# Feed-forward norm of a four-layer graph network: scaling and residual in one VectorE operation, with new lane orders

**Trace summary.** How to read it: one execution, slowest core, us unless ns; L and a number is a source line. 1 busy time by engine, 2 the same in 40 slices (tenths; PEclk the granted TensorE clock), 3 DMA queues, 4 the chain that set the end, 5 groups by cost and what they waited for, 6 DMA issues and landing times.

```text
span 580.0 us, 11804 instructions; the slowest of 8 cores (576.5 to 580.0 us)
## 1 busy us (share of the span) xinstructions
PE 515.1 (89%) x4170; PEld 425.9 (73%) x4170; DVE 443.2 (76%) x1619; ACT 369.0 (64%) x1086; POOL 182.5 (31%) x171
## 2 busy tenths in 40 slices
PE   2899999998988789987989999999996989777997
PEld 1888797787856479765858887778874987556775
DVE  5577748579878887889887467687889897999563
ACT  2289767664376446866996855445793235993994
POOL 1030292407340241616033022553226452045000
PEclk9889999999999989999999999999999999597999
DMA  8920000000000100001000101000000000000001
GB/s 218 305 88 2 2 1 2 2 1 1 19 2 1 37 20 1 2 20 37 2 1 1 56 2 37 1 2 1 3 1 1 2 1 0 3 1 0 3 19 54
DMA packets 10657, 13.83 MB, mean 24 GB/s; under 512 B 992, under 2 KB 9312, under 8 KB 10592
## 3 DMA queue, kind: packets, MB, share of 16 engines
q1 hardware_dynamic: 10592, 13.03, 7.6%
HBM read 10.93 MB, written 2.10 MB: 22 GB/s over the span
## 4 chain that ended last, share of the span: by engine, by line
PE 36%; DVE 28%; issue 20%; ACT 8%; POOL 6%; DMA 1%; SPq 0%; DVEq 0%; POOLq 0%; ACTq 0%
PE bank L508 30%; ACT pr L471 4%; PE bank L607 4%; DVE z L791 3%; DVE st L775 3%; DVE pr L830 3%; ACT pT L478 2%; POOL rstd L349 2%; PE bank L549 1%; DMA cols_s<-cols 1%; DVE pr L895 1%; DVE mv L778 1%; DVE pT L849 1%; DVE hst L969 1%; DVE z L784 1%
## 5 line engine op out<-in xcount | busy, mean ns | idle before, releaser
L471 ACT ACTIVATE pr<-pr,nmax 128x256 f32<-128x256 f32 x320 | 159.5, 507 | 20.6 <-DVE nmax L830 15.7
L478 ACT ACTIVATE pT<-bank 128x512 f32<-128x512 f32 x160 | 92.5, 595 | 40.5 <-PE bank L607 39.9
L349 POOL TENSOR_TENSOR rstd<-var,power 128x2 f32<-128x2 f32 x48 | 35.0, 729 | 260.1 <-DVE var L780 259.8
L830 DVE CUSTOM_DVE_ANT_0 pr<-bank,mask 128x256 f32<-128x256 f32 x256 | 94.0, 419 | 22.8 <-PE bank L508 22.4
L607 PE MATMUL bank<-ident,pr 128*128 128x128 f32 x640 | 92.2, 281 | 9.3 <-DVE nmax L830 5.0
L607 PEld LDWEIGHTS bank<-ident,pr 128*128 128x128 f32 x640 | 72.5, 143 | 24.9 <-issue 10.2
L508 PE MATMUL bank<-qk 32*128 32x256 f32 x768 | 63.1, 303 | 7.7 <-ACT pT L478 3.6
L508 PEld LDWEIGHTS bank<-qk 32*128 32x128 f32 x768 | 51.7, 194 | 21.9 <-issue 6.4
L471 ACT ACTIVATION_READ_ACCUMULATOR pr<-pr,nmax 128x1 f32 x320 | 63.6, 199 | 0.0
L508 PE MATMUL bank<-w_s,pr 128*128 128x256 f32 x256 | 60.0, 385 | 0.0
L508 PE MATMUL bank<-qk,w_high 128*128 128x256 f32 x256 | 52.7, 295 | 3.0 <-DVE qk L799 2.9
(11 more groups left out here) (145 smaller groups left out, 1129.7 us busy)
## 6 DMA issues: line engine op xcount, KB each, us to landing
x<-x SPq DMA_DIRECT2D x8, 256.0 KB, 3.1
adji<-adj SPq DMA_DIRECT2D x8, 256.0 KB, 5.7
out<-x SPq DMA_DIRECT2D x8, 256.0 KB, 2.1
pT<-w SPq DMA_DIRECT2D x1, 1024.0 KB, 13.2
w_s<-w SPq DMA_DIRECT2D x1, 1024.0 KB, 11.1
pT<-wqkv SPq DMA_DIRECT2D x1, 768.0 KB, 7.5
rows_s<-rows SPq DMA_DIRECT2D x1, 768.0 KB, 10.9
pr<-wqkv SPq DMA_DIRECT2D x1, 768.0 KB, 11.8
```

What stands on the lines that cost most here:

```text
L349: nc.gpsimd.tensor_tensor(rstd[l][:], var[l][:], power[:, 0:NT], ALU.pow).then_inc(sem(l, s, "ln_rstd"), 1)
L471: nc.scalar.activation(pr[l][:, h % GROUP, t, :], pr[l][:, h % GROUP, t, :], ACT.Exp, scale=-1.0, bias=nmax[l][:, h, t:t + 1], accum_out=r ...
L478: nc.scalar.activation(pT[l][:, h % GROUP], b[h % 2][:], ACT.Copy).then_inc(sem(l, s, "pT_ready"), 1)
L830: V.tensor_tensor_reduce(pr[l][:, h % GROUP, t, :], b[h % 2][:, t, :], mask[l][:, t, :], -QSCALE, HUGE, ALU.add, ALU.min, nmax[l][:, h, t: ...
```

**Timings so far.**

| what | before |
|---|---|
| time, median of 3 runs | 597.6 us (582.69 to 605.78) |
| the profiled execution's own time | 581.8 us |
| its span on the slowest core | 580.0 us |
| TensorE (PE) busy | 515.1 us, 89% |
| VectorE (DVE) busy | 443.2 us, 76% |
| ScalarE (ACT) busy | 369.0 us, 64% |
| GpSimd (POOL) busy | 182.5 us, 31% |
| spans of the 8 cores | 576.5 to 580.0 us |
| mean granted TensorE clock, by core | 0.967 to 0.975 of full |

**Reference program.**

```python
# layer 0: attention and feed-forward, both with a norm after the residual
x1  = layernorm(h + attn(h, adj) @ Wo.T + bo, ln1_g, ln1_b)
ff  = relu(x1 @ W1.T + b1) @ W2.T + b2
out = layernorm(x1 + ff, ln2_g, ln2_b)      # (r2 - m) * rsqrt(v + EPS) * g + b
x   = x + out                               # the place of the change
# layer 1: messages averaged over the neighbours
# layer 2: four-head graph attention with edge types, a norm for each head
# layer 3: eight-head attention
```

**Patch.**

`add0` moves from GpSimd to VectorE. In place of two operations on 128 x 512 (z times rstd, then x plus z) there are two `scalar_tensor_tensor` on 128 x 256, one for each tile, which compute x = z * rstd + x. The statistics that follow wait for each tile by itself. The semaphore count of `z_scaled` goes, and `xa_ready` now counts two and sits on another semaphore of the lane. All five strings of `ORDER` are new: GpSimd has 136 steps in place of 144, VectorE 616 in place of 608, the others have as many as before. The strings of GpSimd, ScalarE and VectorE are left out below.

```diff
--- before.py
+++ after.py
@@ -80,11 +80,11 @@
 
 TAKES = {
     "sync": {"attn_add"},
-    "gpsimd": {"prepare", "resid", "add0", "stats", "scale", "types_mean"},
+    "gpsimd": {"prepare", "resid", "stats", "scale", "types_mean"},
     "scalar": {"prepare", "setup", "more", "relu", "v", "q", "k", "exp", "move", "spread", "carry", "ff1", "msg", "rows", "h2", "slope"},
     "tensor": {"setup", "adj_turn", "norm", "v", "q", "k", "scores", "turn", "weigh", "spread", "attn_out", "ff1", "ff2", "msg", "upd", "mean",
                "h2", "rows", "strips", "types_out"},
-    "vector": {"setup", "more", "stats", "scale", "relu", "masks", "v", "q", "k", "top", "recip", "normal", "attn_add", "ff1", "ff_add", "upd", "mean_add",
+    "vector": {"setup", "more", "add0", "stats", "scale", "relu", "masks", "v", "q", "k", "top", "recip", "normal", "attn_add", "ff1", "ff_add", "upd", "mean_add",
                "h2", "rows", "sum", "edges", "types_add", "types_mean", "types_gain", "types_end"},
 }
 
@@ -92,25 +92,25 @@
 LANE_STEPS = [(s, *step) for s in STEPS for step in STEPS[s]]
 
 ORDER = {
-    "sync": ("3210011022331032"),
...
-    "tensor": ("000011001210101020102010331200212012003110303002110223102110003010000223122311323021000013223130102032201031120110010002"
-        "303222212213101100020120100103001332002010202020131010111021223233320013331113132102211001012132011201331313010121101330"
-        "303003021100121121230031233121133123121200212012231233322032112323320230330110330322033020222331213301232012002122113212"
-        "312111320322323012311203113320301313133213012323232322132321103111013000020333333331222121310333032021323313031122330133"
-        "33223102122210120031333102131232303231033021320312230230213200220230232023232232"),
...
+    "sync": ("1210223130231030"),
...
+    "tensor": ("000011010101010201013122102323121303121132101012213102311320212203020120021212122012111212222212111122031313133121222301"
+        "012133111312003233203201201110213213113122112211231311310131131232220021013210211213312323201021201321021310231123212213"
+        "121011130313233232032120110021031133321123021302303032133022331032233120332033023010122002021020130013200321021233220022"
+        "203101030211302323031023230103301030023032303023300230012031133333023232322212000300333032002232323230232020200132230230"
+        "02032012323301022002001023133310130030330130130131030310031130031031030103030030"),
...
 }
 
 
@@ -122,7 +122,7 @@
     "A": {"x_loaded": 16, "adj_loaded": 16, "adjf_ready": 1, "adjT_psum": 1, "mask_ready": 1, **LN, "hb_ready": 2, "adj_float": 1, "xplus": 1,
           "q_high": 2, "q_low": 2, "k_high": 2, "k_low": 2, **HEADS_OF_8, "r1_ready": 1},
     "B": {**{n: 3 * k for n, k in LN.items()}, "zT_psum": 2, "hT_ready": 2, "hT_low": 2, "hm_ones": 1,
-          "r1n_ready": 2, "ff1_psum": 4, "ff_act": 6, "ff_dve": 2, "ff2_psum": 2, "r2_ready": 2, "z_scaled": 1, "xa_ready": 1,
+          "r1n_ready": 2, "ff1_psum": 4, "ff_act": 6, "ff_dve": 2, "ff2_psum": 2, "r2_ready": 2, "xa_ready": 2,
           "l1_psum": 2, "hm_ready": 1, "upd_ready": 1, "msg_psum": 2, "deg_step": 6, "msg_ready": 2, "xb_ready": 2},
     "C": {"beyond_col": 1, "beyond_flag": 1, "mask_again": 1, **{n: k for n, k in LN.items() if n != "hT_low"}, "count_psum": 1,
           "l2_psum": 2, "h2_ready": 2, "ends_ready": 2, "lr_psum": 1, "lr_ready": 1,
@@ -135,9 +135,9 @@
 SHARED = {**dict.fromkeys(("adjT_psum", "v_psum", "q_psum", "k_psum", "wo_psum", "ff1_psum", "ff2_psum", "l1_psum", "msg_psum", "count_psum",
                            "l2_psum", "lr_psum", "c2_psum"), "product"),
           **dict.fromkeys(("hT_ready", "q_high", "k_high"), "high_half"), **dict.fromkeys(("hT_low", "q_low", "k_low"), "low_half"),
-          **dict.fromkeys(("r1_ready", "r2_ready", "xb_ready", "xc_ready", "out_ready"), "x_step"),
+          **dict.fromkeys(("r1_ready", "r2_ready", "xa_ready", "xb_ready", "xc_ready", "out_ready"), "x_step"),
           **dict.fromkeys(("c2_ready", "o2_ready", "o2_gain"), "o2_step"),
-          **dict.fromkeys(("hb_ready", "adj_float", "xplus", "hm_ones", "r1n_ready", "z_scaled", "xa_ready", "mask_again", "x_bias"), "pool_made"),
+          **dict.fromkeys(("hb_ready", "adj_float", "xplus", "hm_ones", "r1n_ready", "mask_again", "x_bias"), "pool_made"),
           **dict.fromkeys(("adjf_ready", "ff_act", "hm_ready", "beyond_col", "h2_ready", "lr_ready", "z_slope"), "act_made"),
           **dict.fromkeys(("mask_ready", "ff_dve", "upd_ready", "ends_ready", "lr_low", "s_sum"), "dve_made"),
           "hln_step": "ln_step", "hln_rstd": "ln_rstd"}
@@ -355,12 +355,6 @@
                     pool.wait_ge(sem(l, "A", "adj_float"), nth("A", "adj_float", at, 1))
                     nc.gpsimd.tensor_scalar(mask[l][:], adjn[l], 0.0, MASKED, ALU.is_equal if s == "C" else ALU.is_le, ALU.mult)\
                         .then_inc(sem(l, s, "mask_again"), 1)
-                if what == "add0":
-                    pool.wait_ge(sem(l, "B", "ln_z"), nth("B", "ln_z", at, 4))
-                    pool.wait_ge(sem(l, "B", "ln_rstd"), nth("B", "ln_rstd", at, 2))
-                    nc.gpsimd.tensor_tensor(z[l][:], z[l][:], rstd[l][:, :, None].broadcast_to([P, NT, D]), ALU.mult).then_inc(sem(l, "B", "z_scaled"), 1)
-                    pool.wait_ge(sem(l, "B", "z_scaled"), nth("B", "z_scaled", at, 1))
-                    nc.gpsimd.tensor_tensor(x_s[l][:], x_s[l][:], z[l][:], ALU.add).then_inc(sem(l, "B", "xa_ready"), 1)
                 if what == "resid":
                     if at < LANES:
                         pool.wait_ge(rows_loaded, 16)
@@ -740,7 +734,7 @@
 
             def normalise_from(s, name, l):
                 return {("A", "pre"): ("A", "x_loaded", 16, 0, x_s[l]), ("B", "post1"): ("A", "r1_ready", 1, 0, z[l]),
-                        ("B", "post2"): ("B", "r2_ready", 1, 1, z[l]), ("B", "pre"): ("B", "xa_ready", 1, 0, x_s[l]),
+                        ("B", "post2"): ("B", "r2_ready", 1, 1, z[l]), ("B", "pre"): ("B", "xa_ready", 1, 1, x_s[l]),
                         ("C", "pre"): ("B", "xb_ready", 1, 1, x_s[l]), ("D", "pre"): ("C", "xc_ready", 1, 0, x_s[l])}[s, name]
 
             for s, at, what, arg in in_order("vector"):
@@ -783,6 +777,13 @@
                     for t in range(NT):
                         V.scalar_tensor_tensor(z[l][:, t, :], r2[l][:, t, :], mv[l][:, t, 0:1], row("ln2_g"), ALU.subtract, ALU.mult)\
                             .then_inc(sem(l, "B", "ln_z"), 1)
+                if what == "add0":
+                    dve.wait_ge(sem(l, "B", "ln_rstd"), nth("B", "ln_rstd", at, 2))
+                    dve.wait_ge(sem(l, "A", "xplus"), nth("A", "xplus", at, 1))
+                    for t in range(NT):
+                        dve.wait_ge(sem(l, "B", "ln_z"), nth("B", "ln_z", at, 3 + t))
+                        V.scalar_tensor_tensor(x_s[l][:, t, :], z[l][:, t, :], rstd[l][:, t:t + 1], x_s[l][:, t, :], ALU.mult, ALU.add)\
+                            .then_inc(sem(l, "B", "xa_ready"), 1)
                 if what == "scale" and arg[0] != "post2":
                     n = LN_NO[s, arg[0]]
                     src = normalise_from(s, arg[0], l)[4]
```

More of the change, by code:

```diff
@@ new lines @@
+    "gpsimd": ("011220110032112211131032111222322210113231000220023313301031332122211333000021111131322022223300301221211330333232212303"
+        "0000030330300003"),
+    "scalar": ("000010111010010102001123233211120321120101011233320110112221133212220022000012220221232131232213211011333113213222111111"
+        "111113131003233013322211221212222231121112121201123113313111011212222011121023122121233210222110211301022111132321202030"
+        "211110110331333330333322322003000121200231103332302332203130233201333322230211023333033002322020000220201000003323101122"
+        "121100111333010013121002131323330300033031033000020233333030012023020013223331223222021222220200332132322233300222223032"
+        "02332333302323001032231220300000022000031021011303313013030110333300133003103103101001100333313000300030"),
@@ new lines @@
+    "vector": ("000001100211120101001001311312120230322313102213221212133033123021320112121210022211122022101121121121011121221313221231"
+        "210211131133211000222121123213120132131221202231121131310020131210003121123212212310233332321213220121101321001103012123"
+        "312301323021012130300120131023233133132321001223213012331213323120330013022031023302101331110133022301203330220321300301"
+        "110210230123210212020123233131131020120013122022230023300230013200333222002023133010102123130123301323220302023332030223"
+        "033332032232120312332310203003022302230232033322033000302013102023020001100300323032303030103010330031330300030103121300"
+        "3330010013013030"),
```

**Estimate beforehand.** TensorE was taken to bound the kernel, with at most 65 us idle to win. 581.8 less 3 (orders) and 3 (fused operation) gave about 576 us; some us added for spread made 579 us, range 565 to 600.

**After the run.** New time over old: 0.9377, so faster.

The kernel after takes 545.9 us (median of 10 runs, 544.67 to 548.5). The ratio to the kernel before is 0.9377, with a 95% interval of 0.9349 to 0.9406: 6.2% faster, some 36 us. In some executions the cores of one die are slower, which lifts the median before to 597.1 us; all ratios, times and rows here are of the others, in which the kernel before took about 582 us.

What follows compares the result with a forecast made beforehand.

Steps and rivals of the forecast that it cites:

- The direction: Whole kernel: faster by over 2% at chance 0.27, within 2% at 0.56, slower by over 2% at 0.17.
- The bound: Around the feed-forward norm TensorE, busy 515 of 580 us, sets the pace; at most 65 us idle time can be won.
- The step that failed first: New lane orders: four different lane positions in the work mix better, allowed 3 us, the larger and less certain term.
- The step that failed second: Fused `add0` operation, put at 2 to 4 us, summed with the new orders' 3 us: 581.8 - 3 - 3.
- the two terms: Whole kernel: the fused operation, worth 2 to 4 us, and the new lane orders, allowed 3 us.
- The prediction's upper figure: Lane path at `add0`: 1.5 to 2 us shorter a graph, at most 16 us if all eight were on it.
- VectorE's load: Two added operations per graph at 450 ns give VectorE 7.2 us more work: 450 us, still 65 us under TensorE.
- The strongest case for slower: Last 60 us, few lanes left: TensorE falls from 81% to some 60%, costing 13 us, ending at 595 us or more.

**Why the prediction was wrong.**

The main cause of the measured 36 us is the new lane orders, the order in which each engine takes its steps from the four lanes. With them alone, the scaling and sum (`add0`) still on GpSimd, the kernel took 562.3 us against some 582; the fused VectorE operation alone, with the old orders, made no gain (ratio 1.0052); on the new orders it brought 16.4 us more, to 545.9 us.

- **The direction.** Faster was forecast as a gain of 6 us, to 576 us, stated as 579 us with 565 to 600. The time lies 19 us under the range.
- **The bound was right.** TensorE was to set the pace with at most 65 us of idle time to be won: 26.4 us of that were won, 21.8 us of them in waits for VectorE. A further 7.6 us came from its busy time, with a mean granted clock of 0.975 to 0.987 in place of 0.967 to 0.975, which the prediction didn't count.
- **The step that failed first: the new orders were allowed 3 us.** It was a guess that rested on no row. They gave 20 us alone, and with the fused operation in both they are worth 37 to 39 us. Two parts can be told. The first is that with the old orders VectorE's operations on SBUF often fell beside one of GpSimd's and were held: 64 scalings with a median of 408 ns had a mean of 560 ns before and 445 ns after. The same 1619 instructions of VectorE took 443.2 us with the old orders and 428.9 us with the new. When GpSimd's long operations were cut to two columns, VectorE's time was 427 us with either order, TensorE's waits for VectorE fell by 13.9 us with the old orders and by 2.7 us with the new, and the distance between the orders fell to 25 us. The mean of 560 ns beside the median of 408 ns could have been read before. The second part is those 25 us. With GpSimd's long operations cut, TensorE idled 15.6 us less with the new orders, 9.8 us of it from 120 to 320 us, and was busy 7.0 us less. That the lanes' waits are better filled there is argued from the trace; no run took it alone.
- **The step that failed second: adding the two terms.** The fused operation was put at 2 to 4 us, from two places in the old chain of waits. (They were read as 3.8 us; with a fourth piece, GpSimd's product of 1.05 us at 464.55 us, they hold 4.9 us, which would not have changed the sum much.) With the old orders it gained nothing, with the new ones 16.4 us. The old orders had three to five steps of other lanes between the scaling and the statistics, so VectorE stood only 0.8 us for GpSimd's sum. The new orders have none or one there for six of eight graphs, and with GpSimd's two operations VectorE stood 16.2 us, in seven waits. The prediction's upper figure, 16 us "if all eight were on the path", is close to that. But the match does not show that this stand is the 16.4 us: taken away by moving the statistics up to three steps later, with the sum still on GpSimd, it brought no gain, and the kernel took 12.6 us more, as TensorE's norm transposes waited 22.1 us in place of 10.5. And the fused operation two or three steps earlier in the old orders took the kernel to 2.4% over the kernel before, from 0.5%.
- **VectorE's load was wrong in sign.** Plus 7.2 us was forecast. The new operations took 7.0 us, as priced, but VectorE as a whole went from 443.2 to 434.9 us, because it was held by GpSimd much less.
- **The strongest case for slower did not come.** TensorE was to fall to 60% over the last 60 us with few lanes left, from the 81% of a stretch that ended 40 us before the end. Over the last 60 us it was busy 85%, and 86% before.

What stays open: which feature of the new orders saves the 25 us that don't hang on GpSimd's long operations; no single string was exchanged and measured. Open too is what orders made for the sum on GpSimd would have given.

**What to carry to other kernels.**

Price an operation by the schedule it will run in, not by the one it leaves: the same fusion was worth nothing in one order and 16 us in another. In a kernel of in-order streams that wait for each other, be wary of mending one wait by moving steps of one engine alone: both times it was tried here, the wait turned up in TensorE's stream, at 12.6 us and about 11 us. And compare the mean of each VectorE group with its median before you trust busy time as work: time lost beside GpSimd stands in it and not among VectorE's own waits.

**What the hardware showed that was not expected.**

- Some VectorE operations are held while GpSimd works and are shown as one long busy instruction: 408 ns became up to 1427 ns for a scaling with one SBUF tensor. The sum of two SBUF tensors with its minimum (L895) did the same, below, where the first row shows it alone. The statistics of the norms (L775, one SBUF tensor) never took more than 430 ns in the same trace. VectorE first, then GpSimd:

```profile
431.99 0.42 DVE L895 CUSTOM_DVE_ANT_0 pr<-pT,pr 128x256 f32<-128x256 f32 x1
...
432.34 1.25 DVE L895 CUSTOM_DVE_ANT_0 pr<-pT,pr 128x256 f32<-128x256 f32 x1
...
433.52 1.49 DVE L895 CUSTOM_DVE_ANT_0 pr<-pT,pr 128x256 f32<-128x256 f32 x1
```

```profile
432.04 1.27 POOL L361 TENSOR_TENSOR z<-z,rstd 128x512 f32<-128x512 f32 x1
433.39 1.34 POOL L363 TENSOR_TENSOR x<-x,z 128x512 f32<-128x512 f32 x1
```

  These two GpSimd operations are `add0` itself. With it fused and the old orders kept, the 64 operations of this kind took 24.0 us in place of 26.7.
- TensorE's busy time for 4170 matmul instructions went with the granted clock of the core, not with its idle time: 501.2 us at 0.987, 507.5 at 0.978, 511.9 at 0.976, 515.1 at 0.968, 514.8 at 0.967, 518.3 at 0.962 and 518.8 at 0.955, with 37.6, 38.5, 67.3, 64.9, 45.6, 74.2 and 53.3 us of idle time.
